# A four-layer attention and expert kernel: bf16 operands read as the upper halves of fp32 tiles, the spread on four row groups, and other operands for some VectorE work

### What is the reference?

```python
x = x + _L0_xattn_ref(_layernorm(x), ctx_768, ...)   # dots / (|v| |t|), 128 x 128 per batch
x = x + _L0_ffn_ref(_layernorm(x), ...)
x = x + _L1_xattn_ref(_layernorm(x), ctx_768, ...)   # 16 heads of 8, scores clipped to +-10000, softmax, Wo
x = x + _L1_ffn_ref(_layernorm(x), ...)              # fp4_linear(silu(gate) * up)

# _L0_ffn_ref, for each expert e (xg: the tokens that chose e, padded to 128)
q = (xg @ wq[e] + bq[e]).reshape(b, s, 16, 8)        # k and v in the same way
att = jnp.einsum('bqhd,bkhd->bhqk', q, k) * 0.5
att = jnp.where(validg[:, None, None, :], att, -1e9)
att = jax.nn.softmax(att, axis=-1)
y = jnp.einsum('bhqk,bkhd->bqhd', att, v).reshape(b, s, d) @ wo[e] + bo[e]
out = out.at[bidx, order].add(wg[..., None] * y)

# fp4_quant_dequant: scale = max|x| of the block / 6; x / scale to the nearest of
# 0 0.5 1 1.5 2 3 4 6 with its sign; times scale
```

### What was edited?

- The bf16 tiles `k_bf`, `q_bf` and `qx_bf` go. The matmuls of `moe_max` and `cross_max` read the upper 16 bits of each fp32 element of `k_sb`, `q_slot` and `qx` instead (`upper`, every second bf16 element).
- `moe_sums` puts its rows so that the values for output group g lie on partitions 32g to 32g + 31. `moe_spread` then uses 32 rows for each of its four matmuls, each in a row group of its own, and each writes 128 columns of a bank of its own; before, each used all 128 rows, and all four wrote one bank. `moe_attended` reads them in two halves.
- `moe_weights` writes the reciprocal back to PSUM and multiplies from there.
- `cross_max` on DVE writes its maxima to `combx` in bf16 directly, and the clamp is applied to the transposed values by DVE, in the place of ACT's copy to `mvx`.
- In the FP4 rounding the product with 1 - 2^-24 goes from DVE to POOL (`below`). The weights are quantised in three parts in the place of two.
- The lists of calls of all four engines are in another order, with other banks; the beginning of PE's list is shown.

```diff
-        k_bf, q_bf = sb("k_bf", [P, 2, G, P], BF16), sb("q_bf", [P, 2, 2, G, P], BF16)
...
+            def upper(ap):
+
+                return ap.bitcast(BF16).rearrange("p (t two) -> p t two", two=2)[:, :, 1]
...
             def setup_ffn(n, at):
-                pe.wait_ge(s["wts_q"], 1 if n < 2 else 2)
+                pe.wait_ge(s["wts_q"], n + 1)
...
             def moe_max(b, slot, at0, at1):
-                pe.wait_ge(s["kbf_s"], b + 1)
-                pe.wait_ge(s["qbf_s"], 2 * b + slot + 1)
+                pe.wait_ge(s["k_s"], b + 1)
+                pe.wait_ge(s["qslot_s"], 2 * b + slot + 1)
...
-                        last = mm(ps[i // 2][:, i % 2, g * P:(g + 1) * P], q_bf[rows_of(i), b % 2, slot, g, :],
-                                  k_bf[rows_of(i), b % 2, g, :], start=False, stop=True, skip_group_check=True)
+                        last = mm(ps[i // 2][:, i % 2, g * P:(g + 1) * P], upper(q_slot[rows_of(i), b % 2, slot, g, :]),
+                                  upper(k_sb[rows_of(i), b % 2, g, :]), start=False, stop=True, skip_group_check=True)
...
-                ps = take("den", b, at, (s["den_s"], b + 1))
-                for g in range(G):
+                ps = take("den", b, at, (s["rw_s"], b + 1))
+                for i in range(G):
                     for slot in range(2):
-                        for i in range(G):
-                            last = mm(ps[rows_of(i), 0:P], den_rows[:, 4 * slot + g].rearrange("p a c -> p (a c)"),
+                        for g in range(G):
+                            last = mm(ps[rows_of(g), 0:P], den_rows[:, 4 * slot + i].rearrange("p a c -> p (a c)"),
                                       p_sb[:, 2 * (g // 2) + i // 2, i % 2, g % 2, slot * P:(slot + 1) * P],
-                                      start=g == 0 and slot == 0, stop=g == G - 1 and slot == 1, skip_group_check=True)
+                                      start=i == 0 and slot == 0, stop=i == G - 1 and slot == 1, skip_group_check=True)
                 last.then_inc(s["den_ps"], 1)
 
-            def moe_spread(b, at):
+            def moe_spread(b, at0, at1):
 
                 if b == 0:
                     pe.wait_ge(s["spread_ready"], 1)
                 pe.wait_ge(s["rw_s"], b + 1)
-                ps = take("e", b, at, (s["a_s"], b + 1))
+                ps = (take_pair(at0, (s["a_s"], 2 * b + 1)), take_pair(at1, (s["a_s"], 2 * b + 2)))
+                home["e", b] = at0, at1
                 for g in range(G):
-                    last = mm(ps[:, g * P:(g + 1) * P], spread_rows[:, g].rearrange("p h d -> p (h d)"), w_rec[:],
+                    last = mm(ps[g // 2][:, g % 2, 0:P], spread_rows[rows_of(g)].rearrange("p h d -> p (h d)"), w_rec[rows_of(g), :],
                               start=True, stop=True)
                 last.then_inc(s["e_ps"], 1)
...
-                    last = mm(ps[i // 2][:, i % 2, :], qx_bf[rows_of(i), :], kx_heads[rows_of(i), b % 2], start=True, stop=True)
+                    last = mm(ps[i // 2][:, i % 2, :], upper(qx[rows_of(i), :]), kx_heads[rows_of(i), b % 2], start=True, stop=True)
...
-            front_cT(0, 6); front_n1T(0, 7); setup_cos(4); front_ft(0, 6); front_fv(0, 6); front_dots(0, 6)
-            front_nrm(0, 7); front_cT(1, 4); front_ft(1, 6); front_rt(0, 7); front_n1T(1, 4); front_fv(1, 6)
-            front_dots(1, 6); front_n2T(0, 7); setup_bv(4); front_logits(0, 7); front_nrm(1, 5); setup_ffn(0, 6)
-            moe_q(0, 7); front_sel(0, 6); front_rt(1, 4); moe_k(0, 6); front_wrows(0, 7); setup_ffn(1, 5)
-            moe_max(0, 0, 0, 1); cross_kv(0, 6); front_wsel(0, 7); moe_v(0, 4); front_cT(2, 5); moe_max(0, 1, 0, 1)
-            front_ft(2, 7); cross_kv(1, 6); setup_out_bias(5); moe_mv(0, 7); front_n2T(1, 5); moe_scores(0, 0, 0, 1)
-            front_logits(1, 6); moe_v(1, 7); moe_q(1, 6); moe_k(1, 4); moe_scores(0, 1, 0, 1); moe_q(2, 6)
-            moe_values(0, 0, 5); front_sel(1, 2); moe_sums(0, 3); front_wrows(1, 6); front_sel(2, 5)
...
+            front_cT(0, 6); setup_cos(6); front_ft(0, 6); front_n1T(0, 7); front_fv(0, 7); front_dots(0, 6)
+            front_nrm(0, 7); setup_bv(6); front_cT(1, 7); front_rt(0, 4); front_ft(1, 7); front_n1T(1, 4)
+            front_fv(1, 4); front_n2T(0, 7); front_dots(1, 4); front_logits(0, 7); front_nrm(1, 5); moe_q(0, 7)
+            front_sel(0, 4); front_rt(1, 5); front_wrows(0, 2); moe_k(0, 4); setup_out_bias(6); moe_max(0, 0, 0, 1)
+            cross_kv(0, 7); front_cT(2, 6); moe_v(0, 4); front_wsel(0, 5); moe_max(0, 1, 0, 1); cross_kv(1, 6)
+            front_ft(2, 7); front_n2T(1, 0); moe_mv(0, 2); front_logits(1, 3); moe_v(1, 4); moe_scores(0, 0, 0, 1)
+            moe_k(1, 6); front_sel(1, 7); moe_q(1, 4); moe_scores(0, 1, 0, 1); moe_values(0, 0, 7); front_n1T(2, 6)
+            moe_q(2, 4); front_sel(2, 5); moe_max(1, 0, 0, 1); front_fv(2, 6); moe_q(3, 4); front_dots(2, 6)
+            moe_max(1, 1, 0, 1); moe_k(2, 5); front_wrows(1, 6); front_sel(3, 4); front_nrm(2, 0); moe_mv(1, 6)
+            moe_max(2, 0, 1, 2); moe_sums(0, 6); moe_scores(1, 0, 0, 1); moe_values(0, 1, 7); front_rt(2, 6)
+            front_wsel(1, 4); moe_scores(1, 1, 0, 1); moe_k(3, 4); moe_max(2, 1, 0, 3); moe_values(1, 0, 5)
+            moe_v(2, 4); moe_spread(0, 0, 1); moe_mv(2, 6); moe_sums(1, 7); moe_scores(2, 0, 0, 2)
...
             def setup_spread():
                 link(pool.memset(spread_rows[:], 0.0))
-                link(pool.affine_select(out=spread_rows[:], in_=spread_rows[:], compare_op=ALU.not_equal, fill=1.0, base=0,
-                                        pattern=[[-1, G], [-HD, H], [0, HD]], channel_multiplier=1))
-                pool.affine_select(out=spread_rows[:], in_=spread_rows[:], compare_op=ALU.not_equal, fill=1.0, base=-G,
-                                   pattern=[[-1, G], [-HD, H], [0, HD]], channel_multiplier=1).then_inc(s["spread_ready"], 1)
+                for n in range(2 * G):
+                    last = pool.affine_select(out=spread_rows[:].rearrange("p (i e) d -> p i e d", i=G),
+                                              in_=spread_rows[:].rearrange("p (i e) d -> p i e d", i=G),
+                                              compare_op=ALU.not_equal, fill=1.0, base=-(R * (n // 2) + 4 * (n % 2)),
+                                              pattern=[[-1, G], [-HD, E], [0, HD]], channel_multiplier=1)
+                    if n < 2 * G - 1:
+                        link(last)
+                last.then_inc(s["spread_ready"], 1)
...
+            def below(rec_):
+
+                link(pool.tensor_scalar(rec_, rec_, BELOW_ONE, None, ALU.mult))
+
             def weights_up(n):
-                src = gu_load[:].rearrange("p n c (b k) -> p (n c b) k", k=FB) if n == 0 else \
-                    down_load[:].rearrange("p (b k) -> p b k", k=FB)
+                src = (gu_load[:, n].rearrange("p c (b k) -> p (c b) k", k=FB) if n < 2 else
+                       down_load[:].rearrange("p (b k) -> p b k", k=FB))
                 blocks = src.shape[1]
                 pool.wait_ge(s["wts_rec"], n + 1)
+                below(h_rec[:, 0:blocks])
...
-            def moe_qbf(b, slot):
-                pool.wait_ge(s["q_s"], b + 1)
-                pool.wait_ge(s["sel_s"], b + 1)
-                if b >= 2:
-                    pool.wait_ge(s["mx_ps"], 2 * (b - 2) + slot + 1)
-                pool.tensor_tensor(q_bf[:, b % 2, slot], q_sb[:, b % 2], selT[:, b, slot, :].unsqueeze(1).to_broadcast([P, G, P]),
-                                   ALU.mult).then_inc(s["qbf_s"], 1)
-
-            def moe_qslots(b):
+            def moe_qslot(b, slot):
                 pool.wait_ge(s["q_s"], b + 1)
                 pool.wait_ge(s["sel_s"], b + 1)
                 if b >= 2:
                     pool.wait_ge(s["s_ps"], 2 * (b - 2) + 2)
-                for slot in range(2):
-                    done = pool.tensor_tensor(q_slot[:, b % 2, slot], q_sb[:, b % 2],
-                                              selT[:, b, slot, :].unsqueeze(1).to_broadcast([P, G, P]), ALU.mult)
-                done.then_inc(s["qslot_s"], 1)
+                pool.tensor_tensor(q_slot[:, b % 2, slot], q_sb[:, b % 2], selT[:, b, slot, :].unsqueeze(1).to_broadcast([P, G, P]),
+                                   ALU.mult).then_inc(s["qslot_s"], 1)
...
             def norm_up(b):
 
                 pool.wait_ge(s["q4_rec"], b + 1)
+                below(n_rec[:])
...
             def hidden_up(b):
                 pool.wait_ge(s["qh_rec"], b + 1)
+                below(h_rec[:, 0:I // FB])
...
             def moe_k(b):
-                ps = bank[home["k", b]]
                 act.wait_ge(s["k_ps"], b + 1)
                 if b >= 2:
-                    act.wait_ge(s["mx_ps"], 2 * (b - 2) + 2)
-                copy(k_bf[:, b % 2].rearrange("p g t -> p (g t)"), ps).then_inc(s["kbf_s"], 1)
-                if b >= 2:
                     act.wait_ge(s["s_ps"], 2 * (b - 2) + 2)
```

(106 more changed lines are left out.)

240 lines of the change are left out of this document (90 added, 150 removed).

### What does the profiler show before the change?

One profiled execution on the slowest core, in us unless ns is written; L12 is line 12 of the kernel. 1 busy time (PEld: TensorE's weight loads), 2 busy tenths in 40 slices (PEclk: granted clock), 3 DMA queues, 4 the chain that ended last, 5 costly groups with the idle time before them and its releaser, 6 DMA issues.

```text
span 252.9 us, 7792 instructions
## 1 busy us (share of the span) xinstructions
PE 218.5 (86%) x2985; PEld 155.6 (62%) x2985; DVE 190.0 (75%) x384; ACT 150.8 (60%) x406; POOL 143.5 (57%) x220
## 2 busy tenths in 40 slices
PE   0678979999999998999999999999999997975553
PEld 0428847878676777668776766576567665552332
DVE  8762585576659479397589769999998999898870
ACT  3863398974789754872883885664764736333120
POOL 3066499397777078751342485376645947576421
PEclk9999999999999999999999999999999998897795
DMA  5501300000000000000000000000000000000000
GB/s 153 143 24 44 99 0 0 4 3 3 0 6 0 3 3 0 3 4 3 3 4 3 3 3 0 3 4 4 1 3 13 0 3 12 0 13 13 0 21 21
DMA packets 7892, 3.90 MB, mean 15 GB/s; under 512 B 2231, under 2 KB 7857, under 8 KB 7857
## 3 DMA queue, kind: packets, MB, share of 16 engines
q1 hardware_dynamic: 6272, 2.63, 3.9%
q10 hardware_dynamic: 1584, 0.79, 1.1%
HBM read 2.89 MB, written 0.52 MB: 14 GB/s over the span
## 4 chain that ended last, share of the span: by engine, by line
PE 66%; DVE 16%; issue 8%; ACT 5%; POOL 3%; ACTq 1%; POOLq 0%; DVEq 0%
PE pair L363 6%; PE pair L389 6%; PE pair L377 6%; PE pair L300 5%; DVE pair L1377 3%; PE pair L401 3%; PE pair L325 2%; PE pair L477 2%; PE pair L455 2%; PE pair L413 2%; PE pair L480 2%; PE pair L335 2%; PE pair L244 2%; PE pair L298 2%; PE pair L515 2%
## 5 line engine op out<-in xcount | busy, mean ns | idle before, releaser
L1330 DVE TENSOR_REDUCE comb<-pair 128x8 bf16<-128x1024 f32 x32 | 38.2, 1224 | 9.3 <-PE pair L340 9.2
L1006 ACT ACTIVATE p_sb<-pair 128x1024 f32<-128x1024 f32 x32 | 31.6, 1021 | 16.5 <-PE pair L367 16.4
L1377 DVE TENSOR_SCALAR pair<-pair 128x1024 f32<-128x1024 f32 x16 | 19.2, 1226 | 7.1 <-PE pair L455 7.1
L625 POOL TENSOR_SCALAR ln_var<-ln_sq 128x1 f32<-128x1 f32 (+2 forms) x22 | 4.3, 196 | 35.4 <-ACT junk L835 35.4
L722 POOL TENSOR_TENSOR q_slot<-q_sb,selT 128x512 f32<-128x512 f32 x16 | 18.2, 1156 | 9.0 <-PE pair L367 9.0
L713 POOL TENSOR_TENSOR q_bf<-q_sb,selT 128x512 bf16<-128x512 f32 x16 | 18.5, 1161 | 5.1 <-ACT q_sb L964 2.5
L1365 DVE TENSOR_REDUCE shift_f<-pair 128x8 f32<-128x1024 f32 x16 | 19.2, 1217 | 0.4 <-PE pair L441 0.3
L363 PE MATMUL pair<-q_slot,k_sb 32*128 32x256 f32 x256 | 18.4, 399 | 1.1 <-issue 0.7
L377 PE MATMUL pair<-p_sb,v_sb 128*32 128x256 f32 x256 | 17.1, 384 | 0.0
L1067 ACT ACTIVATE px<-pair 128x1024 f32<-128x1024 f32 x16 | 16.1, 1025 | 1.4 <-PE pair L466 1.3
L389 PE MATMUL pair<-p_sb,den_rows 128*32 128x128 f32 x512 | 15.6, 274 | 0.0
(11 more groups left out here) (248 smaller groups left out, 618.9 us busy)
## 6 DMA issues: line engine op xcount, KB each, us to landing
out_dram<-result SPq DMA_DIRECT2D x8, 64.0 KB, 1.6
wq_load<-in_L_ffn_wq_dram ACTq DMA_DIRECT2D x1, 256.0 KB, 3.1
wk_load<-in_L_ffn_wk_dram ACTq DMA_DIRECT2D x1, 256.0 KB, 3.7
wv_sb<-in_L_ffn_wv_dram ACTq DMA_DIRECT2D x1, 256.0 KB, 4.3
wo_sb<-in_L_ffn_wo_dram SPq DMA_DIRECT2D x16, 16.0 KB
x_sb<-in_x_dram SPq DMA_DIRECT2D x1, 256.0 KB, 4.3
x_sb<-in_x_dram SPq DMA_DIRECT2D x1, 192.0 KB, 3.0
c_sb<-in_ctx_dram SPq DMA_DIRECT2D x1, 192.0 KB, 4.3
```

The lines of the kernel that those rows point to most:

```text
L1006: act.activation(p_sb[:, 2 * gp + r].rearrange("p k a t -> p (k a t)"), pair_row[home["s", b, gp][r]], ACT.Exp).then_inc(s["exp_s"], 1)
L1330: dve.tensor_reduce(comb[:, b % 2, slot, 2 * r:2 * r + 2, :, 0].rearrange("p i g -> p (i g)"), pair[home["mx", b, slot][r]][:].rearrange(" ...
L1377: dve.tensor_scalar(ps, ps, -CLAMP, CLAMP, ALU.max, ALU.min).then_inc(s["clip_s"], 1)
```

### How long did it take before?

| | |
|---|---|
| device time, median of 3 runs | 257.39 us (255.84 to 258.81) |
| the profiled execution's own time | 254.65 us |
| its span in the profile | 252.9 us |
| PE busy | 218.5 us (86%), 2985 instructions |
| PEld busy | 155.6 us (62%) |
| DVE busy | 190.0 us (75%), 384 instructions |
| ACT busy | 150.8 us (60%), 406 instructions |
| POOL busy | 143.5 us (57%), 220 instructions |
| chain that ended last | PE 66%, DVE 16%, issue 8%, ACT 5%, POOL 3% |
| granted TensorE clock, mean | 0.969 |

### What happened to the run time?

The kernel now needs 5.0% more time.

The changed kernel took 268.95 us (268.12 to 269.31, 4 runs) against 258.1 us before (255.84 to 260.03): 1.050 times as long, 95% interval 1.045 to 1.055. The forecast was 250 us. The profiled execution took 268.84 us with a span of 266.8 us; the granted clock was 0.937 on average, 0.969 in the profiled one of before.

What follows compares the result with a forecast made beforehand. PE was taken as the bound from 40 to 200 us, short serial steps after 220 us; 257.4 - 5.5 (PE) - 3 (DVE, late) - 1 (startup) = 247.9, plus about 2 back: 250 us, 243 to 258 in 8 of 10 cases.

Steps and rivals of the forecast that it cites:

- DVE's sum: DVE over the whole kernel: rounding multiplies, clamp and weight product save, halved attended product costs more; net about 7 us saved.
- That term: DVE's late saving, perhaps 3 us of its net 7 us, between 160 and 230 us; 3 us taken off the total.
- the sum: Whole kernel: 257.4 - 5.5 (PE) - 3 (DVE, late) - 1 (startup) = 247.9 us, plus about 2 back: 250 us.
- the 5.5 us of PE's busy time: PE's spread: from about 9.1 us to 2.6 to 4.5 us, about 5.5 us saved, nearly all where PE is full.
- The startup term: Start of the kernel: first maxima and q products start sooner, saving 1 us.
- The term for four PSUM banks: Spread takes four PSUM banks where maxima and scores use them; with k_sb and q_slot freed later, about 2 us back.
- The savings of DVE, ACT and POOL: DVE net 7 us; ACT loses copies of 4.8, 3.0, 2.3 us; POOL loses 18.5 us, gains some 4 us.
- The rival named in the forecast: Strided bf16 reads at half rate, 7 us more on PE, bank waits take the spread's saving: 261 us; slower 0.13.

### Why was the prediction wrong?

The kernel became 5.0% slower where a gain of 3% was forecast. The main cause is the new order of the calls in the first 60 us. It put setup work that is needed late ahead of work that PE needs at once, in two places. With the making of `spread_rows` and `sums` moved to a gap of POOL and the rounding of the third part of the weights behind the second batch, and nothing else touched, the changed kernel took 262.2 us (258.8 to 264.9) in the place of 269.0, against 257.4 for the kernel before: 6.8 of 11.6 us by the medians, and by the ratios 1.1% (0.1 to 2.0%) above the kernel before in the place of 5.0%. The rounding alone was worth 4.5 us (270.4 to 265.9), and the setup another 3.7 once it stood where nobody waited behind it.

**The durations of the changed operations were forecast well, but DVE's sum was not.** The spread was to cost 2.6 to 4.5 us and costs 4.0 (9.1 before); strided bf16 halves were to cost nothing and take 6.7 us (6.9); the weight product was to take 300 ns and takes 291. DVE's clamp of 128 x 128 was put at 2.3 us and takes 2.3; the halved attended product was put at 1 us more and takes 0.8 more (6.3 against 5.5). DVE was to be busy about 7 us less and was busy 1.9 us less (188.1 in the place of 190.0): the element-wise operations of the rounding of weights and hidden values (on `h_v` and `h_e`) took 21.2 us in the place of 14.4. That term alone, 3 us in the sum, does not turn a gain into a loss.

**The step that failed is the sum: it took the 5.5 us of PE's busy time off the end one for one, and the order of calls as neutral.** PE was busy 219.4 us after and 218.5 before. The 5.1 us less in the spread were taken up by other matmuls, some of them at a fallen clock (the sums 17.0 us in the place of 15.6, and 15.7 again with the two moves), and PE's idle time, span less busy, grew from 34.4 to 47.4 us. The rewritten lists were open to reading ahead of any run, though the diff above shows only the head of PE's: POOL's list began with `setup_spread()`, eight linked operations, ahead of `setup()`, which makes the identity.

**The startup term had the wrong sign.** It was to give 1 us; in the trace the first matmul on `vt`, in the cosine map, moved from 10.6 to 13.7 us, behind 4.3 us of POOL's work on `spread_rows`. What such a place costs depends on what stands behind it: moved alone to just ahead of the keys of batch 0, the same setup left the time at 270.4 us, as PE's scores then waited 2.1 us for the keys; only in POOL's gap behind these did it stop to cost.

**A rounding ahead of the maxima was not in the forecast at all.** DVE waited 4.0 us for POOL and worked 6 us on weights needed much later, and PE stood for 4.0 us. A part of the 6 us is DVE against POOL: the last operation of the rounding, two operands in SBUF with 352 columns, took 2.10 us while POOL squared `vt` for 2.17 us, and 0.77 us before. The trace agrees with the Trainium skill, "SBUF — State Buffer", section "Who interferes with whom", by which a DVE instruction with two SBUF inputs contends with a GpSimd instruction that reads SBUF. The product that now has one of its operands in PSUM fits this: it took between 292 and 875 ns before and 291 ns on average after.

**The clock fell around PE's wait.** PE stood from 57.4 to 61.4 us; the granted clock was 0.50 in the stretch from 60 to 64 us and 0.76 and 0.66 in the two of 4 us behind it. Eight matmuls for k took 1.92 us, where eight of the same form had taken 1.05. That is the lower of the two levels (1.2 GHz in the place of 2.4). The two moves kept the clock at 1.00 up to 220 us. A wait is not needed for such a fall, though: with the operations in the order of before, the clock went to 0.50 from about 61 to 67 us after PE had been busy without a break since 44 us. What lowers it there is open.

**The term for four PSUM banks was mis-sized, and whether it is a cost depends on the order.** The forecast gave back 2 us for it. With the operations in the order of before, the spread on four banks took the kernel from 261.4 to 284.0 us, 22.6 us more, about 11 us of them PE's waits straight ahead of the spread for ACT to empty the pairs. Only one choice of pairs was run in that order. In the new order, with the two moves, it is the other way: four banks 262.2 us, one bank 270.8 us. The Trainium skill, "TensorEngine Tiling (Array Packing)", section "Gotcha 1: PSUM Pressure", says that row tiles write to different banks and so raise the pressure on PSUM; the first pair of numbers agrees with it, and the second shows that in an order made for it four banks need not cost time.

**The savings of DVE, ACT and POOL brought almost nothing, as PE set the pace, and one of them cost a little.** In the old order, with the spread as before, halves, PSUM reciprocal, moved clamp and POOL products together gave 261.4 us, slower than before by 1.4% (0.7 to 2.2%), although DVE was busy 179.6 us in the place of 190.0. With the clamp put back ahead of the transposition, the rest gave 256.0 us, 0.8% faster (0.4 to 1.2%). The profiled executions of these two differ by 4.6 us. Some 2.9 us of that are there at the first matmul of the cross stage's maxima (90.2 and 87.3 us), before any clamp, and go with the fall of the clock from 61 to 67 us that only the first of them has. Behind that, PE waits 1.9 us longer for clipped scores (2.7 against 0.8 us), since the moved clamp makes DVE's list wait 8.0 us for PE's transposition; this is what the moved clamp is shown to cost. In the changed kernel DVE waits only 2.2 us for the transposition, and PE stands 2.2 us ahead of the matmuls on `mvx`, 0.8 before, so the moved clamp is at most a small part of its loss.

**The rival named in the forecast** (halves at half rate and bank waits, 261 us) pointed the right way for the wrong reasons: neither shows in the changed kernel's trace. The halves run at full rate, and PE stands 0.5 us ahead of the spread.

**Open:** what is left between the changed kernel with the two moves and the kernel before, 4.8 us by the medians and 1.1% by the ratio. In the profiled executions (spans of 258.5 and 252.9 us) it arises late: the first exponentials of the cross stage start at 107.0 and 106.6 us, the last at 223.8 and 221.4, and the last sum of the cross stage into x at 232.2 and 227.4. The products with the last exponentials took 3.4 us, with the clock at 0.50 from 226 to 228 us, and 2.0 us before, with the clock at 1.00. No run took this apart. The clamp was not put back in that order, nor was the order of before repaired for four banks.

### What carries over to other kernels?

Where each engine walks a fixed list, price the list, not only the operations: for every call that the change moves forward, ask who waits behind it and when its result is wanted. Setup wanted late must stand in a gap of its engine, not just anywhere but the head; the same 5 us cost nothing only behind the keys. A cheaper form that holds more buffers (four banks for one) has to be judged with an order made for it: here it was worth 8.6 us in one order and cost 22.6 us in the other. And a move that shortens an engine's busy time can still lengthen its list, if it brings a wait for another engine with it: the moved clamp saved DVE about 1 us of work and had PE wait 1.9 us more. Last, before a difference in time is put down to a change, look where in the trace it begins: 2.9 of 4.6 us began before the changed call ran at all.

### What did the runs show of the hardware?

- Eight matmuls of one form (128 x 128 in fp32) took 1.05 us at a granted clock of 1.00 and 1.92 us at 0.50, behind a wait of PE of 4 us. Within 60 to 72 us, behind that wait, the clock was 0.50, 0.76 and 0.66 in stretches of 4 us.
- The clock can also fall with no wait ahead of it: in one run it was 1.00 from 56 to 60 us and 0.62 and 0.52 in the next two stretches of 4 us, with PE busy 4.00 us in each of the three.
- A reciprocal written back to PSUM in place costs no more than one into SBUF (964 and 952 ns for 128 x 128), and the product that reads it there takes 290 to 292 ns each time.
- Matmuls of 32 rows and 128 columns in fp32, each with a row group and a bank of its own, come to 62 ns a piece (4.0 us for 64), against 142 ns at full height.
- Reading every second bf16 of an fp32 tile, as the moving and as the stationary operand, costs a matmul nothing that shows: 219 ns against 214 ns each.
